# The element-wise products and sums of the GpSimd engine, cut into instructions of one 128 x 256 tile

## The chip, the core and the metric

The kernel runs on one NeuronCore of a Trainium2 chip. The time is that of one execution on the device, in microseconds (us). The core's engines run at the same time and wait for each other through semaphores: PE (TensorE, matrix products), DVE (VectorE), ACT (ScalarE), POOL (GpSimd) and SP (SyncE, which here issues all transfers).

## What is computed

The input is `x` (8192 rows of 256 columns: 128 graphs of 64 nodes) and one 64 x 64 adjacency matrix for each graph. `D` is 256.

```python
h = relu(layernorm(x))
for l in range(3):                                   # the graph network
    scores = leaky_relu(h @ a_i[l] + (h @ a_j[l]).T + b[l])    # of each pair of nodes
    attn = softmax(where(mask, scores, -inf))
    h1 = layernorm(h + attn @ h) * g1[l] + beta1[l]
    ff = gelu(h1 @ W1[l] + b1[l]) @ W2[l] + b2[l]    # 256 -> 1024 -> 256
    h = layernorm(h1 + ff) * g2[l] + beta2[l]
x = x + h
r = relu(layernorm(x))
out = x + r + r @ Wl + counts_of_labels @ bias       # counts from the adjacency matrix
```

The products by W1 and W2 are made as three products of float16 halves (high by high, high by low, low by high), so every operand has a high half and a low half, which is the remainder.

## The kernel before

The rows are worked in 16 groups of 512. A group is `R` = 4 tiles of 128 partitions x 256 columns, so a buffer of a group (`h`, `y`, `hb`, `xs`, `x2`, `x_again`) holds 128 x 1024 float32 values. A group goes through the three layers, and one layer of one group is a unit. The 48 units stand in a fixed order (`ORDER`), in which in the steady part every third unit is the last layer of a group. `body(j)` is written once for each engine, and is the slot of unit `j`. In one slot the engines work on several units: `s` = j+2 (scores), `w` = j+1 (mixing and first layer norm), `now` = j (the 8 chunks `c` of the feed-forward part), `v` = j-1 (its end and second layer norm), `a2` and `a3` = j-2 and j-3 (the last map, only where the unit ends its group). Every engine goes through its own instructions in program order.

Inside a slot, for the chunks c = 0 to 7:

- PE makes the first product into `ps_h` (L914, three buffers), ACT the gelu (L594) and the high half `act_hi` (L598), DVE the low half `act_lo` (L861), PE the second product (L927) three chunks later. The first product of a chunk waits for the `act_lo` of three chunks before, which frees its buffer.
- DVE makes the dots of the scores at c = 0 and 1 (L742, eight products with a sum over 256 columns, of two tensors in SBUF), `u` at c = 2 (L758), `y` at c = 3 (L770). The statistics of `y` end in `var` (L724) and `neg_mean` (L725), each 128 x 4. `h_lo` (L796) comes at c = 5. In slots where `a2` ends its group DVE also makes `r_lo` (L802) at c = 4 and the one-hot labels (L813, onto the tile printed as `stage`), four at c = 5 and four at c = 6. PE's count products (L1004) at c = 7 need all eight. Such a slot is called an ending slot below.
- ACT normalises `u` to `h` (L586, L612) and `y` to `xn` (L631, four tiles), with the scale and shift that POOL makes (L486, L488).
- POOL's work in a slot, in this order: `diag` (L507), in a slot behind an ending unit `x_again` + beta2 (L513), the scale and shift of the first layer norm, `hb` = h x g1 over 1024 columns (L525), the scale and shift of the second layer norm, `hb` + c1 over 1024 columns (L531), and then twice `xn` x g2 (L548) and the sum with beta2 or `x_again` (L552), over 512 columns each.

The body of that last part reads:

```python
for i in range(2):
    half_rows = slice(2 * i, 2 * i + 2)
    pool.wait_ge(xn_ready, v.done(R, R // 2 * (i + 1)))
    nc.gpsimd.tensor_tensor(to[:, half_rows, :], xn[:, half_rows, :], rows_of(g2_r, v.p, 2), ALU.mult).then_inc(xg_ready, 1)
    pool.wait_ge(xg_ready, v.done(2, i + 1))
    nc.gpsimd.tensor_tensor(to[:, half_rows, :], to[:, half_rows, :], rest[:, half_rows, :], ALU.add).then_inc(x_ready, 1)
```

`rows_of` repeats a row of 256 columns over the tiles, with a step of zero.

Of the kernel before, what the change touches and what calls it, by code (L numbers as in the profile page):

```python
# [32 lines left out]
ALU = mybir.AluOpType  # L33
# [3 lines left out]
P = 128  # L37
N = 64
D = 256
# [3 lines left out]
L = 3  # L43
LABELS = 16
LO = 32
R = 4
# [70 lines left out]
def gnn_block(nc, x, adj, adjt_g, attn_w, attn_b, w1, b1, w2, b2, g1, g1_row, beta1, beta1_row, g2, beta2, wl, lab, out):  # L117
# [7 lines left out]
    with ctx:  # L125
# [64 lines left out]
        h = u  # L190
# [171 lines left out]
        def _(sp):  # L362
# [34 lines left out]
            def body(j):  # L397
# [27 lines left out]
                if v.ends():  # L425

                    n = v.group()
                    wait(sp, x_ready, Unit(j - 2).done(2, 2))
                    sp.dma_start(x_again[:, :, :], x_g[n]).then_inc(x_again_loaded, 16)
                    wait(sp, adjt_h_ready, n)  # L430
                    for s in range(2):
                        sp.dma_start(adjt_in[s * N:(s + 1) * N, :], adjt_g[n]).then_inc(adjt_loaded, 16)
# [24 lines left out]
        def _(pool):  # L457
# [22 lines left out]

            def rows_of(tile, l, tiles=R):
                return tile[:, l, :].unsqueeze(1).to_broadcast([P, tiles, D])

            def scale_and_shift(ln, done, value):
# [5 lines left out]
            def body(j):  # L490
# [18 lines left out]
                if v.ends():  # L509

                    g = v.group()
                    pool.wait_ge(x_again_loaded, g * 16 + 16)
                    nc.gpsimd.tensor_tensor(x_again[:, :, :], x_again[:, :, :], rows_of(beta2_r, L - 1), ALU.add).then_inc(x_again_ready, 1)  # L513
                if a2.ends():
# [7 lines left out]
                if w.there():  # L522
                    pool.wait_ge(h_ready, w.done(R, R))
                    wait(pool, y_ready, upto(v, 2))
                    nc.gpsimd.tensor_tensor(hb[w.j % 2][:, :, :], h[:, :, :], rows_of(g1_r, w.p), ALU.mult).then_inc(hg_ready, 1)  # L525
                if v.there():
                    pool.wait_ge(y_var, v.done(2, 2))
                    scale_and_shift(LN_Y, y_rstd, v.done(2, 1))
                if w.there():
                    pool.wait_ge(hg_ready, w.done(1, 1))  # L530
                    nc.gpsimd.tensor_tensor(hb[w.j % 2][:, :, :], hb[w.j % 2][:, :, :], rows_of(c1_r, w.p), ALU.add).then_inc(hb_ready, 1)  # L531
                if j < TURN and j == 1:

                    pool.wait_ge(rows_scaled, 2)
                if v.there():


                    if v.p < L - 1:
                        to, rest = xs[X_OF[v.following().j]], rows_of(beta2_r, v.p)

                        wait(pool, u_ready, X_FREED[v.following().j] * R)
                    else:
                        to, rest = x2[v.group() % 2], x_again[:, :, :]
                        wait(pool, result_ready, (v.group() - 1) * 2)
                    for i in range(2):
                        half_rows = slice(2 * i, 2 * i + 2)
                        pool.wait_ge(xn_ready, v.done(R, R // 2 * (i + 1)))
                        nc.gpsimd.tensor_tensor(to[:, half_rows, :], xn[:, half_rows, :], rows_of(g2_r, v.p, 2), ALU.mult).then_inc(xg_ready, 1)  # L548
                        pool.wait_ge(xg_ready, v.done(2, i + 1))
                        if v.p == L - 1 and i == 0:  # L550
                            pool.wait_ge(x_again_ready, v.group() + 1)
                        nc.gpsimd.tensor_tensor(to[:, half_rows, :], to[:, half_rows, :], rest[:, half_rows, :], ALU.add).then_inc(x_ready, 1)  # L552

# [113 lines left out]
        def _(dve):  # L667
# [59 lines left out]
            def body(j):  # L727
                a3, a2, v, now, w, s, e = (Unit(j + i) for i in (-3, -2, -1, 0, 1, 2, 3))
                for c in range(C):
                    if c == 0 and j == -2:  # L730
                        dve.wait_ge(attn_in, 16 * 2)
                    if c in (0, 1) and s.there():

                        if s.p == 0:
                            dve.wait_ge(in_ready, s.group() * R + R // 2 * (c + 1))
                        else:
                            dve.wait_ge(x_ready, s.previous().done(2, c + 1))
                        for r in HALVES[c]:
                            for i in range(2):

                                wait(dve, dots_ready, s.done(2 * R, 2 * r + i - 1))
                                nc.vector.tensor_tensor_reduce(dots_junk[:, i, :], xs[X_OF[s.j]][:, r, :], attn_r[:, s.p, i, :], 1.0 / SA,  # L742
                                                               attn_b_r[:, s.p:s.p + 1] if i == 0 else 0.0, ALU.mult, ALU.add,
                                                               s_ij[:, s.j % 2, i, r:r + 1]).then_inc(dots_ready, 1)
                    last_step = c == 1 and a2.ends()
                    if last_step:

                        dve.wait_ge(x_ready, a2.done(2, 2))
                        statistics(LN_LAST, x2[a2.group() % 2], last_stats)
                    mix_step = c == 2 and w.there()  # L750
                    if mix_step:

                        wait(dve, hg_ready, w.done(1))
                        dve.wait_ge(inv_ready, w.done(1, 1))
# [9 lines left out]
                    if tail_step:  # L764

                        dve.wait_ge(hb_ready, v.done(1, 1))
                        wait(dve, xg_ready, v.done(2))
                        for i in range(2):
# [130 lines left out]
        def _(pe):  # L899
# [36 lines left out]
            def body(j):  # L936
                a3, a2, v, now, w, s, e = (Unit(j + i) for i in (-3, -2, -1, 0, 1, 2, 3))
                for c in range(C):
# [14 lines left out]
                    if c == 1 and w.there():  # L953
# [4 lines left out]
                        else:  # L958
                            pe.wait_ge(x_ready, w.previous().done(2, 2))
                        wait(pe, u_ready, w.done(R))  # L960
# [99 lines left out]
```

## Time and profile before

| what | us |
|---|---|
| median of 3 runs (lowest, highest) | 1511.09 (1509.57, 1513.84) |
| the profiled execution, its own time | 1511.14 |
| its span (first to last instruction) | 1509.4 |
| PE busy | 1313.7 |
| DVE busy | 1287.7 |
| ACT busy | 997.4 |
| POOL busy | 740.9 |

An execution's time is a little longer than its span, by 1.7 us here. Busy time counts an instruction from its start to its end, also where it stands still within, so an instruction that waits for something after its start shows as a longer one. Idle time of an engine is shown with what ended it, the releaser. The mean granted share of TensorE's clock over the execution was 0.956.

### The profile page before, as it was taken

The page shows a single profiled execution, that of the slowest core. Times are in us where ns is not written, and L with a number is a line of the kernel's source. Part 1 is how long each engine was busy: PE and PEld are TensorE (multiplying, and loading weights), DVE is VectorE, ACT ScalarE, POOL GpSimd, SP SyncE. Part 2 cuts the span into 40 slices and gives each one's busy share as a digit, 9 for nine tenths or more (in the row PEclk, how much of TensorE's full clock was granted, in tenths as well). Part 3 has the DMA queues.
Part 4 walks back from the last instruction along what each step waited for, and adds up shares of the span by engine and source line. Part 5 has one row for each costly group of instructions (what it writes and reads, how often), then busy time and mean ns, then how long its engine had stood idle before and what let it go on. Part 6 is the DMA issues. An engine that isn't in the chain of part 4 may idle for free.

```text
span 1509.4 us, 24171 instructions
## 1 busy us (share of the span) xinstructions
PE 1313.7 (87%) x8256; PEld 867.6 (57%) x8256; DVE 1287.7 (85%) x3496; ACT 997.4 (66%) x1613; POOL 740.9 (49%) x627
## 2 busy tenths in 40 slices
PE   5798988888899898979798897988989799799894
PEld 4565655555556465646466564755646466466562
DVE  6889888889989898889989889798999888888753
ACT  3667767766857685757857576686767757766642
POOL 2434545545535453645635465454645535635632
PEclk9999999999999999989999998999989999999997
DMA  7120111212221221212211131212212111111322
GB/s 251 33 56 19 29 42 40 48 38 54 49 54 36 63 40 33 69 29 64 45 47 35 28 81 28 64 24 55 63 32 57 35 29 42 37 29 35 64 63 76
DMA packets 177481, 76.18 MB, mean 50 GB/s; under 512 B 145968, under 2 KB 173648, under 8 KB 177360
## 3 DMA queue, kind: packets, MB, share of 16 engines
q1 hardware_dynamic: 177360, 74.66, 21.0%
q8 instruction: 65, 1.06, 0.3%
q14 instruction: 56, 0.46, 0.1%
HBM read 32.69 MB, written 8.39 MB: 27 GB/s over the span
## 4 chain that ended last, share of the span: by engine, by line
DVE 34%; PE 27%; ACT 22%; issue 9%; POOL 5%; DMA 3%; SPq 0%; ACTq 0%; DVEq 0%; POOLq 0%
PE ps_h L914 9%; PE ps_f L927 9%; DVE dots_junk L742 7%; DVE act_lo L861 6%; DVE stage L813 5%; ACT ps_h L594 4%; DVE stats L715 4%; ACT y L631 3%; DVE u L758 3%; ACT L594 3%; ACT L626 2%; ACT h_hi L618 2%; PE ps_a L1004 2%; PE ps_a L989 2%; ACT act_hi L598 2%
## 5 line engine op out<-in xcount | busy, mean ns | idle before, releaser
L914 PE MATMUL ps_h<-ht,w_hi 128*128 128x512 f16 x1536 | 472.3, 390 | 81.0 <-DVE act_lo L861 75.5
L927 PE MATMUL ps_f<-w_hi,act_hi 128*128 128x256 f16 x1536 | 424.2, 276 | 50.4 <-DVE y L770 50.4
L594 ACT ACTIVATE ps_h<-ps_h,b_f 128x512 f32<-128x512 f32 x384 | 251.0, 654 | 321.9 <-PE ps_h L914 319.9
L927 PE MATMUL ps_f<-w_lo,act_hi 128*128 128x256 f16 x1536 | 423.8, 276 | 0.0
L927 PE MATMUL ps_f<-w_hi,act_lo 128*128 128x256 f16 x1536 | 423.7, 276 | 0.0
L861 DVE SCALAR_TENSOR_TENSOR act_lo<-ps_h,act_hi 128x512 f16<-128x512 f32 x384 | 261.6, 684 | 114.2 <-ACT act_hi L598 110.4
L914 PE MATMUL ps_h<-ht,w_lo 128*128 128x512 f16 x768 | 298.7, 389 | 0.0
L486 POOL TENSOR_TENSOR rstd<-var,half 128x4 f32<-128x4 f32 x128 | 146.2, 1142 | 271.0 <-DVE neg_mean L725 271.0
L914 PEld LDWEIGHTS ps_h<-ht,w_hi 128*128 128x128 f16 x1536 | 147.8, 99 | 200.4 <-DVE act_lo L861 90.6
L598 ACT ACTIVATE act_hi<-ps_h 128x512 f16<-128x512 f32 x384 | 229.3, 597 | 12.2
L927 PEld LDWEIGHTS ps_f<-w_hi,act_hi 128*128 128x128 f16 x1536 | 151.9, 99 | 110.8 <-issue 68.7
L525 POOL TENSOR_TENSOR hb<-u,g_r 128x1024 f32<-128x1024 f32 x48 | 112.8, 2350 | 161.4 <-ACT u L612 161.4
L927 PEld LDWEIGHTS ps_f<-w_lo,act_hi 128*128 128x128 f16 x1536 | 152.0, 99 | 47.6 <-issue 1.1
L927 PEld LDWEIGHTS ps_f<-w_hi,act_lo 128*128 128x128 f16 x1536 | 152.1, 99 | 19.3
L914 PEld LDWEIGHTS ps_h<-ht,w_lo 128*128 128x128 f16 x768 | 76.9, 100 | 96.0 <-issue 9.4
L531 POOL TENSOR_TENSOR hb<-hb,c_r 128x1024 f32<-128x1024 f32 x48 | 117.3, 2443 | 0.2
L507 POOL TENSOR_TENSOR diag<-delta,s_ij 128x256 f32<-128x256 f32 x48 | 29.4, 612 | 176.2 <-DVE s_ij L742 173.5
L548 POOL TENSOR_TENSOR xs<-y,g_r 128x512 f32<-128x512 f32 x64 | 82.1, 1282 | 65.2 <-ACT y L631 65.2
L742 DVE CUSTOM_DVE_ANT_0 dots_junk<-xs,attn_r,attn_b_r 128x256 f32<-128x256 f32 x192 | 114.0, 594 | 0.0
L586 ACT ACTIVATE u<-u,shift,rstd 128x256 f32<-128x256 f32 x96 | 52.4, 593 | 85.3 <-POOL shift L488 85.1
L631 ACT ACTIVATE y<-y,shift,rstd 128x256 f32<-128x256 f32 x192 | 99.1, 589 | 12.5 <-POOL shift L488 12.5
L742 DVE CUSTOM_DVE_ANT_0 dots_junk<-xs,attn_r 128x256 f32<-128x256 f32 x192 | 106.9, 557 | 0.0
(95 smaller groups left out, 2107.0 us busy)
## 6 DMA issues: line engine op xcount, KB each, us to landing
x_in<-in_x SPq DMA_DIRECT2D x16, 512.0 KB, 4.4
stage<-in_x SPq DMA_DIRECT2D x16, 512.0 KB, 4.3
out<-stage SPq DMA_DIRECT2D x32, 256.0 KB, 2.4
stage<-in_w SPq DMA_DIRECT2D x6, 1024.0 KB, 9.2
adjt_in<-in_adj_t SPq DMA_DIRECT2D x32, 128.0 KB, 3.9
adj_in<-in_adj SPq DMA_DIRECT2D x16, 128.0 KB, 2.7
attn_r<-in_attn_w SPq DMA_DIRECT2D x1, 768.0 KB, 5.2
ht<-h_hi SPq DMA_TRANSPOSE x48, 3.0
```

The lines of the kernel that those rows point to most:

```text
L486: nc.gpsimd.tensor_tensor(rstd[:, ln, :], var[:, ln, :], half[:, :], ALU.pow).then_inc(done, 1)
L525: nc.gpsimd.tensor_tensor(hb[w.j % 2][:, :, :], h[:, :, :], rows_of(g1_r, w.p), ALU.mult).then_inc(hg_ready, 1)
L531: nc.gpsimd.tensor_tensor(hb[w.j % 2][:, :, :], hb[w.j % 2][:, :, :], rows_of(c1_r, w.p), ALU.add).then_inc(hb_ready, 1)
L548: nc.gpsimd.tensor_tensor(to[:, half_rows, :], xn[:, half_rows, :], rows_of(g2_r, v.p, 2), ALU.mult).then_inc(xg_ready, 1)
L594: nc.scalar.activation(held[:, :], held[:, :], ACT.Gelu, bias=b1_f[:, now.p, c:c + 1], scale=1.0 / (SA * SW)).then_inc(act_ready, 1)
L598: nc.scalar.activation(act_hi[:, c % RING, :], held[:, :], ACT.Copy, scale=SA).then_inc(act_hi_ready, 1)
L631: nc.scalar.activation(xn[:, r, :], y[:, r, :], ACT.Identity, bias=shift[:, LN_Y, r:r + 1], scale=rstd[:, LN_Y, r:r + 1]).then_inc(xn_read ...
L742: nc.vector.tensor_tensor_reduce(dots_junk[:, i, :], xs[X_OF[s.j]][:, r, :], attn_r[:, s.p, i, :], 1.0 / SA, attn_b_r[:, s.p:s.p + 1] if i ...
L813: one = nc.vector.tensor_scalar(onehot[:, l, :], adjt_h[:, :], labels[:, l:l + 1], None, ALU.is_equal)
L861: nc.vector.scalar_tensor_tensor(out=act_lo[:, chunk % RING, :], in0=ps_h[(of.j * C + chunk) % HELD][:, :], scalar=SA, in1=act_hi[:, chunk ...
L914: mm = nc.tensor.matmul(ps_h[(v.j * C + c) % HELD][:, :], a[:, v.p, k, c * P:(c + 1) * P], ht[v.j % 2][:, b, :, k, :], start=(k == 0 and n ...
L927: mm = nc.tensor.matmul(ps_f[r // 2][:, r % 2, :], a[:, c % RING, r * P:(r + 1) * P], b[:, v.p, c, :], start=(c == 0 and r % 2 == 0 and n ...
```

## The change

Each product and sum of POOL over 1024 columns (L513, L525, L531) becomes four instructions of 256 columns, and each one over 512 columns (L548, L552) becomes two. The broadcast view `rows_of` goes. The semaphores `x_again_ready`, `hg_ready`, `hb_ready`, `xg_ready` and `x_ready` count four tiles for a unit where they counted one or two, and those who wait for them wait for the same data as before. A product of `xn` now waits for its own tile and not for two. What the other engines issue is not changed.

```diff
@@ SP
-                    wait(sp, x_ready, Unit(j - 2).done(2, 2))
+                    wait(sp, x_ready, Unit(j - 2).done(R, R))
@@ POOL
-                    nc.gpsimd.tensor_tensor(x_again[:, :, :], x_again[:, :, :], rows_of(beta2_r, L - 1), ALU.add).then_inc(x_again_ready, 1)
+                    for r in range(R):
+                        nc.gpsimd.tensor_tensor(x_again[:, r, :], x_again[:, r, :], beta2_r[:, L - 1, :], ALU.add).then_inc(x_again_ready, 1)
...
-                    nc.gpsimd.tensor_tensor(hb[w.j % 2][:, :, :], h[:, :, :], rows_of(g1_r, w.p), ALU.mult).then_inc(hg_ready, 1)
+                    for r in range(R):
+                        nc.gpsimd.tensor_tensor(hb[w.j % 2][:, r, :], h[:, r, :], g1_r[:, w.p, :], ALU.mult).then_inc(hg_ready, 1)
...
-                    pool.wait_ge(hg_ready, w.done(1, 1))
-                    nc.gpsimd.tensor_tensor(hb[w.j % 2][:, :, :], hb[w.j % 2][:, :, :], rows_of(c1_r, w.p), ALU.add).then_inc(hb_ready, 1)
+                    pool.wait_ge(hg_ready, w.done(R, R))
+                    for r in range(R):
+                        nc.gpsimd.tensor_tensor(hb[w.j % 2][:, r, :], hb[w.j % 2][:, r, :], c1_r[:, w.p, :], ALU.add).then_inc(hb_ready, 1)
...
-                    for i in range(2):
-                        half_rows = slice(2 * i, 2 * i + 2)
-                        pool.wait_ge(xn_ready, v.done(R, R // 2 * (i + 1)))
-                        nc.gpsimd.tensor_tensor(to[:, half_rows, :], xn[:, half_rows, :], rows_of(g2_r, v.p, 2), ALU.mult).then_inc(xg_ready, 1)
-                        pool.wait_ge(xg_ready, v.done(2, i + 1))
-                        if v.p == L - 1 and i == 0:
-                            pool.wait_ge(x_again_ready, v.group() + 1)
-                        nc.gpsimd.tensor_tensor(to[:, half_rows, :], to[:, half_rows, :], rest[:, half_rows, :], ALU.add).then_inc(x_ready, 1)
+                    for r in range(R):
+                        pool.wait_ge(xn_ready, v.done(R, r + 1))
+                        nc.gpsimd.tensor_tensor(to[:, r, :], xn[:, r, :], g2_r[:, v.p, :], ALU.mult).then_inc(xg_ready, 1)
+                        pool.wait_ge(xg_ready, v.done(R, r + 1))
+                        if v.p == L - 1 and r == 0:
+                            pool.wait_ge(x_again_ready, (v.group() + 1) * R)
+                        nc.gpsimd.tensor_tensor(to[:, r, :], to[:, r, :], rest(r), ALU.add).then_inc(x_ready, 1)
@@ DVE, and PE at its wait for x_ready in the same way
-                            dve.wait_ge(x_ready, s.previous().done(2, c + 1))
+                            dve.wait_ge(x_ready, s.previous().done(R, R // 2 * (c + 1)))
...
-                        dve.wait_ge(hb_ready, v.done(1, 1))
-                        wait(dve, xg_ready, v.done(2))
+                        dve.wait_ge(hb_ready, v.done(R, R))
+                        wait(dve, xg_ready, v.done(R))
```

The same place in POOL's program, a plain slot of the steady part, before the change; what stands in brackets is what an instruction waits for:

```order
L486 TENSOR_TENSOR rstd<-var,half 128x4 [waits u_var]
L488 TENSOR_TENSOR shift<-neg_mean,rstd 128x4 [waits u_rstd]
L525 TENSOR_TENSOR hb<-u,g_r 128x1024 [waits y_ready,h_ready]
L486 TENSOR_TENSOR rstd<-var,half 128x4 [waits y_var]
L488 TENSOR_TENSOR shift<-neg_mean,rstd 128x4 [waits y_rstd]
L531 TENSOR_TENSOR hb<-hb,c_r 128x1024 [waits hg_ready]
L548 TENSOR_TENSOR xs<-y,g_r 128x512 [waits xn_ready,u_ready]
L552 TENSOR_TENSOR xs<-xs,beta_r 128x512 [waits xg_ready]
```

and with the change, where the lines have moved by a few numbers:

```order
L483 TENSOR_TENSOR rstd<-var,half 128x4 [waits u_var]
L485 TENSOR_TENSOR shift<-neg_mean,rstd 128x4 [waits u_rstd]
L524 TENSOR_TENSOR hb<-u,g_r 128x256 [waits y_ready,h_ready]
L524 TENSOR_TENSOR hb<-u,g_r 128x256 x3
L483 TENSOR_TENSOR rstd<-var,half 128x4 [waits y_var]
L485 TENSOR_TENSOR shift<-neg_mean,rstd 128x4 [waits y_rstd]
L531 TENSOR_TENSOR hb<-hb,c_r 128x256 [waits hg_ready]
L531 TENSOR_TENSOR hb<-hb,c_r 128x256 x3
L547 TENSOR_TENSOR xs<-y,g_r 128x256 [waits xn_ready,u_ready]
L551 TENSOR_TENSOR xs<-xs,beta_r 128x256 [waits xg_ready]
```

The order of the steps stays. Of the four products of `hb`, and of the four sums, only the first waits for anything, and the other three follow it directly. For `xs` the pair of product and sum comes four times where it came twice, and every sum waits for its own product.

## Rows read from the trace of the kernel before

**Rows 1.** The page, part 1: busy us, share of the span, instructions
```profile
PE 1313.7 (87%) x8256; PEld 867.6 (57%) x8256; DVE 1287.7 (85%) x3496; ACT 997.4 (66%) x1613; POOL 740.9 (49%) x627
```

**Rows 2.** The page, part 4: the chain that ended last, shares by line
```profile
PE ps_h L914 9%; PE ps_f L927 9%; DVE dots_junk L742 7%; DVE act_lo L861 6%; DVE stage L813 5%; ACT ps_h L594 4%; DVE stats L715 4%; ACT y L631 3%; DVE u L758 3%; ACT L594 3%; ACT L626 2%; ACT h_hi L618 2%; PE ps_a L1004 2%; PE ps_a L989 2%; ACT act_hi L598 2%
```

**Rows 3.** One line's POOL instructions: count, ns min/median/max, first and last start, form
```profile
L525 POOL TENSOR_TENSOR hb<-u,g_r x48: 2342/2350/2357, 45.5 to 1420.4; 128x1024 f32<-128x1024 f32 x48
L548 POOL TENSOR_TENSOR xs<-y,g_r x64: 1260/1268/1505, 102.4 to 1377.6; 128x512 f32<-128x512 f32 x64
L507 POOL TENSOR_TENSOR diag<-delta,s_ij x48: 612/612/614, 23.0 to 1383.5; 128x256 f32<-128x256 f32 x48
```

**Rows 4.** Stretch 1284 to 1294, POOL, then ACT: start us, duration us, instruction
```profile
1286.63 1.27 POOL L548 TENSOR_TENSOR x<-y,g_r 128x512 f32<-128x512 f32 x1 [1.59 <-ACT y L631]
...
1289.20 1.26 POOL L548 TENSOR_TENSOR x<-y,g_r 128x512 f32<-128x512 f32 x1
1290.54 1.33 POOL L552 TENSOR_TENSOR x<-x,stage 128x512 f32<-128x512 f32 x1
...
1285.90 1.57 ACT L631 ACTIVATE y<-y,shift,rstd 128x256 f32<-128x256 f32 x3
```

**Rows 5.** Everything, 1114.0 to 1114.2: start us, duration us, instruction
```profile
1112.88 1.42 DVE L813 TENSOR_SCALAR stage<-adjt_h,labels 128x512 f16<-128x512 f16 x1
1112.89 1.26 POOL L552 TENSOR_TENSOR xs<-xs,beta_r 128x512 f32<-128x512 f32 x1
...
1114.11 1.31 POOL L548 TENSOR_TENSOR xs<-y,g_r 128x512 f32<-128x512 f32 x1
```

**Rows 6.** DVE groups by form: count, busy us, mean ns, idle before
```profile
L742 DVE CUSTOM_DVE_ANT_0 dots_junk<-xs,attn_r 128x256 f32<-128x256 f32 x192 | 106.9, 557 | 0.0
...
L813 DVE TENSOR_SCALAR stage<-adjt_h,labels 128x512 f16<-128x512 f16 x128 | 102.6, 862 | 0.6
L796 DVE SCALAR_TENSOR_TENSOR h_lo<-u,h_hi 128x1024 f16<-128x1024 f32 x48 | 80.6, 1679 | 18.6 <-ACT h_hi L618 18.6
L724 DVE TENSOR_SCALAR var<-mv 128x4 f32<-128x4 f32 x128 | 80.4, 628 | 4.4
```

**Rows 7.** DVE, one line's instructions: count, ns min/median/max
```profile
L813 DVE TENSOR_SCALAR stage<-adjt_h,labels x128: 337/349/2324, 349.3 to 1491.5; 128x512 f16<-128x512 f16 x128
L724 DVE TENSOR_SCALAR var<-mv x128: 169/171/1418, 6.7 to 1483.7; 128x4 f32<-128x4 f32 x128
L725 DVE TENSOR_SCALAR neg_mean<-mv x128: 154/160/165, 6.8 to 1483.8; 128x4 f32<-128x4 f32 x128
```

**Rows 8.** DVE, stretch 1288 to 1295
```profile
1289.28 1.47 DVE L742 CUSTOM_DVE_ANT_0 dots_junk<-xs,attn_r,attn_b_r 128x256 f32<-128x256 f32 x1
...
1290.68 1.48 DVE L742 CUSTOM_DVE_ANT_0 dots_junk<-xs,attn_r 128x256 f32<-128x256 f32 x1
...
1292.49 0.41 DVE L742 CUSTOM_DVE_ANT_0 dots_junk<-xs,attn_r 128x256 f32<-128x256 f32 x1
```

**Rows 9.** Stretch 1101 to 1108: POOL, then DVE
```profile
1102.73 2.34 POOL L525 TENSOR_TENSOR hb<-u,g_r 128x1024 f32<-128x1024 f32 x1 [3.35 <-ACT u L612]
...
1103.71 1.40 DVE L724 TENSOR_SCALAR var<-mv 128x4 f32<-128x4 f32 x1
...
1105.09 1.21 DVE L802 TENSOR_TENSOR r_lo<-stage,r_hi 128x1024 f16<-128x1024 f32 x1
```

**Rows 10.** The chain of waits, 1087 to 1127: start us, us, what
```profile
1108.41 3.11 DVE stage L813 x4
...
1112.12 4.80 DVE stage L813 x4
```

**Rows 11.** Who waited for whom: us in total, times, longest us
```profile
DVE act_lo L861 <- ACT act_hi L598: 110.4, 69, 5.7
...
ACT y L631 <- POOL shift L488: 12.5, 2, 11.0
...
DVE stats L715 <- POOL x L552: 1.7, 2, 1.3
```

More of the change, by code:

```diff
@@ L479, in _ @@
             pool.wait_ge(masks, MASK_STEPS)
-            def rows_of(tile, l, tiles=R):
-                return tile[:, l, :].unsqueeze(1).to_broadcast([P, tiles, D])
             def scale_and_shift(ln, done, value):
@@ L538, in body @@
                     if v.p < L - 1:
-                        to, rest = xs[X_OF[v.following().j]], rows_of(beta2_r, v.p)
+                        to, rest = xs[X_OF[v.following().j]], lambda r: beta2_r[:, v.p, :]
                         wait(pool, u_ready, X_FREED[v.following().j] * R)
                     else:
-                        to, rest = x2[v.group() % 2], x_again[:, :, :]
+                        to, rest = x2[v.group() % 2], lambda r: x_again[:, r, :]
                         wait(pool, result_ready, (v.group() - 1) * 2)
-                    for i in range(2):
-                        half_rows = slice(2 * i, 2 * i + 2)
-                        pool.wait_ge(xn_ready, v.done(R, R // 2 * (i + 1)))
-                        nc.gpsimd.tensor_tensor(to[:, half_rows, :], xn[:, half_rows, :], rows_of(g2_r, v.p, 2), ALU.mult).then_inc(xg_ready, 1)
-                        pool.wait_ge(xg_ready, v.done(2, i + 1))
-                        if v.p == L - 1 and i == 0:
-                            pool.wait_ge(x_again_ready, v.group() + 1)
-                        nc.gpsimd.tensor_tensor(to[:, half_rows, :], to[:, half_rows, :], rest[:, half_rows, :], ALU.add).then_inc(x_ready, 1)
+                    for r in range(R):
[5 more added lines that the diff above has]
+                        nc.gpsimd.tensor_tensor(to[:, r, :], to[:, r, :], rest(r), ALU.add).then_inc(x_ready, 1)
             program(body)
@@ L746, in body @@
                     if last_step:
-                        dve.wait_ge(x_ready, a2.done(2, 2))
+                        dve.wait_ge(x_ready, a2.done(R, R))
                         statistics(LN_LAST, x2[a2.group() % 2], last_stats)
@@ L751, in body @@
                     if mix_step:
-                        wait(dve, hg_ready, w.done(1))
+                        wait(dve, hg_ready, w.done(R))
                         dve.wait_ge(inv_ready, w.done(1, 1))
@@ L958, in body @@
                         else:
-                            pe.wait_ge(x_ready, w.previous().done(2, 2))
+                            pe.wait_ge(x_ready, w.previous().done(R, R))
                         wait(pe, u_ready, w.done(R))
```

## The prediction, made before the changed kernel ran

> **What bounds the kernel now.** I read the shares of busy time first. DVE is busy for 85% of the span, PE for 87%, ACT for 66%, and POOL, whose work is changed, for 49% [rows 1]. None is near full, so I went to the chain that ended last: PE, DVE and ACT lines alternate on it, and two DVE lines stand high, the dots L742 with 7% and the one-hot labels L813 with 5% [rows 2]. POOL's products do not stand among its costly lines. If POOL's durations were all that changes, little would follow.
>
> The rows by line show why more can. L813 takes 337 ns at least and 862 ns in the mean, 2324 ns at most [rows 6, 7]. `var` L724 takes 169 ns at least, 628 in the mean and 1418 at most [rows 6, 7]. The same instruction on the same shape does not vary by eight times through its own work. Side by side in time the two engines explain it: `var` starts at 1103.71, inside L525, which runs from 1102.73 to 1105.07, and ends at 1105.11 [rows 9]. The two slow dots at 1289.28 and 1290.68 (1.47 and 1.48 us, against 0.41 for one at 1292.49 [rows 8]) each end 0.29 us after a POOL instruction does: those end at 1290.46 and 1291.87 [rows 4]. So **a DVE instruction of these kinds stands still until the POOL instruction in flight ends**. L861, L758 or L715 are not of these kinds. The longest wait never passes one POOL instruction: L813's 2324 less 337 is 1.99 us, below L525's 2.35 [rows 3, 7]. The Trainium skill says the same of the cause, in "SBUF — State Buffer", section "Who interferes with whom": a VectorE instruction with two inputs in SBUF or in a two-port mode and a GpSimd instruction that reads SBUF lock each other out, each for a whole instruction.
>
> How much is this? Over the minimum, L813 loses 128 x (862 - 337) = 67 us, L724 128 x (628 - 169) = 59, L742's second form 192 x (557 - 410) = 28 and its first some 23, h_lo L796 48 x (1679 - 1210) = 23 (its unhindered time taken as that of L802, of the same size) [rows 6 to 9]: 200 us of DVE's 1287.7. Part of it is covered: DVE itself waits 110 us for ACT's act_hi in 69 places [rows 11].
>
> **What a piece costs.** No plain product over 256 columns is in the trace. 1024 columns take 2350 ns and 512 take 1268 [rows 3], so 512 columns more cost 1082 ns and a piece is 1268 - 541 = 727 ns. `diag`, which has 256 columns but reads its operands with steps of zero, takes 612 [rows 3]: that is the bound from below. Above I take 800, the line's value and one more gap between a product and its sum (1290.54 - 1289.20 - 1.26 = 0.08 us [rows 4]). I use 727, since the changed operands are plain. A POOL instruction that waits for nothing starts 0.04 us before the end of the one ahead (L548 at 1114.11, L552 until 1114.15 [rows 5]), so pieces follow each other at 0.69 us, and a product and its sum take 0.81 + 0.69 = 1.50.
>
> - `hb`: three gaps of 0.69 and 0.73 make 2.79 us for each of L525 and L531, against 2.35: +0.44.
> - `xs`: four pairs end 3 x 1.50 + 0.81 + 0.73 = 6.04 us after the start, now 5.24 (1286.63 to 1291.87 [rows 4]). The start comes about 0.5 earlier, since one tile of `xn` is waited for and not two (ACT makes three in 1.57 us [rows 4]). So the last `xs` is 0.3 later.
> - POOL's busy time: 112 instructions of 1024 columns (48 + 48 + 16) gain 0.56 each, 192 of 512 columns gain 0.19: +98 us, to about 840. It had half the span idle.
>
> **What a wait costs then.** It would be a quarter if each waiting DVE instruction met one POOL instruction. Where DVE issues several of these kinds in a row, it doesn't: the first gets in between two pieces, the next piece starts in the meantime, and the second DVE instruction waits for that. The trace has this pattern already with the long ones. L813 starts at 1112.88, waits for L552 to end at 1114.15, ends at 1114.30; L548 has begun at 1114.11, loses some 0.05 us (1.31 against 1.26) and holds the next L813 [rows 5]. So in a run of them DVE's pace is one instruction for each POOL piece, about 0.74 us (0.69 and 0.05).
>
> 1. **One-hot labels.** 13 of the 16 groups meet POOL's work (in the last three POOL is idle there). Of L813's 102.6 us those three take about 2.3 each, at a pace of 0.26 x 8 plus the tail, which leaves (102.6 - 7) / 13 = 7.4 us for a group, in line with 3.11 + 4.80 of one [rows 6, 10]. With pieces: 8 x 0.74 = 5.9. That is 1.5 less for 13 groups, 19 us. All of it lies on the chain up to PE's count products, which need the last label.
> 2. **Dots.** The 28 us of the second form are 26 held dots at 1.07 us, and with some 22 of the first form they make 48, in about 32 slots: 16 with two as in [rows 8] and 16 with one. POOL's remaining work of 2.6 us at 1289.28 lets two dots through now, four with pieces, while it ends 0.3 later: 0.8 - 0.3 = 0.5 less in the first kind, 0.3 in the second, 13 us, of which I take half to be on the chain (L742's 7% [rows 2] is some 106 us, of about 200 that all dots take): 7 us.
> 3. **var, neg_mean, r_lo.** Pieces of L525 would end at 1103.46, 1104.15, 1104.84 and 1105.52 [rows 9]. `var` from 1103.71 gets in at 1104.15 and not at 1105.07. But neg_mean, never over 165 ns [rows 7] since POOL has so far waited for it, would now be held by the third piece, and in an ending slot r_lo by the fourth: it starts at 1105.5, now at 1105.09. That is a loss of 0.4 in 13 slots, 5 us. In plain slots act_lo stands between and DVE has slack before ACT: nothing.
> 4. **h_lo.** Its 23 us are waits for L531, each of up to 1.8 us; with pieces they are 0.5 or so and 7 us in all. That is 16 us less of DVE's time, of which I count a third, 5 us, since h_lo stands just before the places where DVE waits for ACT. Waits of the same kind on smaller lines I leave out.
> 5. **POOL's own path.** The scale and shift of `y` come 0.44 later, and ACT's `xn` waited for it only twice [rows 11]. The last `xs` is 0.3 later, and DVE waited for it for 1.7 us in all [rows 11]. At the end of the kernel nothing else covers POOL: +2 us.
>
> Sum: -19 - 7 + 5 - 5 + 2 = **-24 us, so 1511.1 - 24 = 1487** against the profiled execution (1511.14, its median of three runs being 1511.09, so both serve).
>
> With a piece of 612 ns the pace falls to 0.62: the labels give 13 x 8 x 0.12 = 12 us more, term 3 is nothing, and `xs` ends 0.9 us earlier, which in 32 slots, half on the chain, is 14 us more on the dots: 1487 - 12 - 5 - 14 = 1456. With 800 ns the pace is 0.81: the labels give 7 less, the dots nothing, term 3 costs 10: 1487 + 7 + 7 + 5 = 1506.
>
> **The rivals.**
>
> *A: every wait shrinks to the rest of one piece.* If the DVE instruction that follows is let through before the next piece takes hold, a held instruction loses 0.36 us in the mean where it lost 1.0 to 2.0. L813 has 5% of the chain, some 80 of its 102.6 us, and L742 half of its time, so I take 60% of the 200 us, 120, to be on it; about two thirds of that goes: 78 us less, 1433. For it speaks that the first four L813 of [rows 10] took 3.11 us, one long wait and three free ones; but there POOL had nothing ready, and against it stands [rows 5], where the next one is held at once. The Trainium skill's rule of whole-instruction locks, by itself, halves or quarters each wait in this way.
>
> *B: the pieces of a run let nothing in.* The three that wait for nothing start before the one ahead has ended. If a DVE instruction must wait for the whole run, L724 (held some 45 times: 59 us at 1.3) and the first label of 13 groups wait 0.44 longer, neg_mean and the rest as now: 0.44 x 58 = 26 us less what is hidden, and POOL's sum before `xs` lies 0.44 later, so some +12 us: 1523, **slower**. It decides from the point at which a held DVE instruction's duration passes one piece. The Trainium skill gives a reason, in "GPSIMD Engine Reference", section "Instruction dispatch": each of the cores starts the next instruction as soon as its own share is done. Against it is [rows 5] again: L548 waited for nothing, began 0.04 us early, and L813 got in all the same.
>
> *C: the time won on DVE goes into waits for ACT and PE.* For it are the 110 us that DVE waits for act_hi [rows 11]. Then -5 to +5: 1511. Against it, the labels lie on a stretch without such a wait [rows 10].
>
> *D: the code does not do what it says.* The order of the steps is the same and only the number of instructions grows, so I give this nothing.
>
> **How the numbers follow.** Forecast (1487, its own range 1456 to 1506) 0.60; A 0.15; B 0.11; C 0.14. About 0.3% (4.5 us) is what a measurement of this kernel can tell from no change. The forecast gives 0.58 to faster and 0.02, its upper edge, to the same; A is faster, B slower; C is split into 0.04, 0.08 and 0.02. Faster 0.77, same 0.10, slower 0.13. The range for 8 in 10 takes in the forecast's and reaches to A on one side and into C on the other: 1440 to 1513.
>
> **What would show it.** Right: a POOL piece at 0.73 us; L813 in an ending slot with nearly every instruction at 0.7 to 0.85 us and none over 1.1, eight of them in about 5.9 us; neg_mean with durations of 0.8, which it never had; more dots held, each for less; L724's mean at 0.35 to 0.45; POOL busy for 840 us. A DVE maximum of 2.8 us or more on L724 would show B, L813's mean under 0.55 would show A. If L813 and the dots change as said and the span doesn't, it is C, and DVE's wait for act_hi will have grown. The forecast is wrong if the span is within 5 us of before, or if a piece takes over 0.8.

## The result

The changed kernel takes 1437.49 us (median; 1435.02 to 1437.56), the kernel before 1510.33 in the runs beside it. The ratio is 0.951, 95% interval 0.949 to 0.953. So it is 73 us faster where 24 were forecast, and 2.5 us outside the range. The page of the changed kernel, busy time and the chain by line:

```profile
PE 1291.4 (90%) x8256; PEld 864.9 (60%) x8256; DVE 1206.2 (84%) x3496; ACT 996.4 (69%) x1613; POOL 864.5 (60%) x1155
...
DVE dots_junk L741 8%; PE ps_h L913 7%; PE ps_f L926 7%; DVE act_lo L860 7%; DVE stats L714 5%; ACT ps_h L593 4%; DVE u L757 4%; ACT y L630 4%; DVE stage L812 3%; POOL rstd L483 3%; ACT act_hi L597 3%; ACT L593 3%; ACT L625 2%; PE ps_a L988 2%; ACT h_hi L617 2%
```

POOL is busy for 864.5 us (740.9 before) and DVE for 81 us less. The one-hot labels, now L812, fall from 5% of the chain to 3%, PE's products from 9% each to 7% [rows 2]. Most lines of the changed file are one lower than before, POOL's sum of `hb` is L531 in both.

The pieces cost what was forecast, and `neg_mean` did not behave as forecast (count, ns min/median/max):

```profile
L524 POOL TENSOR_TENSOR hb<-u,g_r x192: 715/725/1712, 45.7 to 1353.8; 128x256 f32<-128x256 f32 x192
L724 DVE TENSOR_SCALAR neg_mean<-mv x128: 155/161/718, 6.7 to 1411.4; 128x4 f32<-128x4 f32 x128
```

A piece has a median of 725 ns (727 forecast). `neg_mean` was to be held by a piece in every slot; one of 128 was.

The DVE groups that answer to [rows 6]: count, busy us, mean ns:

```profile
L741 DVE CUSTOM_DVE_ANT_0 dots_junk<-xs,attn_r,attn_b_r 128x256 f32<-128x256 f32 x192 | 123.0, 641 | 0.0
L741 DVE CUSTOM_DVE_ANT_0 dots_junk<-xs,attn_r 128x256 f32<-128x256 f32 x192 | 120.9, 630 | 0.0
...
L795 DVE SCALAR_TENSOR_TENSOR h_lo<-u,h_hi 128x1024 f16<-128x1024 f32 x48 | 72.9, 1519 | 28.4 <-ACT h_hi L617 27.3
...
L812 DVE TENSOR_SCALAR stage<-adjt_h,labels 128x512 f16<-128x512 f16 x128 | 58.4, 518 | 0.6
...
L723 DVE TENSOR_SCALAR var<-mv 128x4 f32<-128x4 f32 x128 | 35.0, 274 | 4.4
```

The labels fall from 862 to 518 ns, `var` from 628 to 274, `h_lo` from 1679 to 1519. The dots, which were to lose time, gained it: 557 and 594 ns before, now 630 and 641, 23 us more in all. More of them meet a piece, each for less.

To see where the 73 us are, I took as a slot the time from one first `u` (L758, now L757) to the next. 12 of the 47 hold both runs of labels. They took 33.4 us in the mean before and take 28.3 now: 60 us. The 35 others went from 27.7 to 27.5: 9 us. So most of the gain is in the ending slots, 5 us in each. Here is POOL in such a slot, of the changed kernel (start us, duration us; the last of a merged row's pieces ends it):

```profile
1049.55 3.76 POOL L524 TENSOR_TENSOR hb<-u,g_r 128x256 f32<-128x256 f32 x4 [3.35 <-ACT u L611]
1053.28 2.21 POOL L483 TENSOR_TENSOR rstd<-var,half 128x4 f32<-128x4 f32 x1
1055.57 0.20 POOL L485 TENSOR_TENSOR shift<-neg_mean,rstd 128x4 f32<-128x4 f32 x1
1055.73 3.16 POOL L531 TENSOR_TENSOR hb<-hb,c_r 128x256 f32<-128x256 f32 x4
1058.85 0.77 POOL L547 TENSOR_TENSOR xs<-y,g_r 128x256 f32<-128x256 f32 x1
```

and DVE beside it:

```profile
1050.53 0.46 DVE L723 TENSOR_SCALAR var<-mv 128x4 f32<-128x4 f32 x1
1050.90 0.15 DVE L724 TENSOR_SCALAR neg_mean<-mv 128x4 f32<-128x4 f32 x1
1050.97 1.76 DVE L801 TENSOR_TENSOR r_lo<-stage,r_hi 128x1024 f16<-128x1024 f32 x1
...
1053.25 1.21 DVE L795 SCALAR_TENSOR_TENSOR h_lo<-u,h_hi 128x1024 f16<-128x1024 f32 x1
...
1054.83 1.14 DVE L812 TENSOR_SCALAR stage<-adjt_h,labels 128x512 f16<-128x512 f16 x4
...
1056.49 2.55 DVE L812 TENSOR_SCALAR stage<-adjt_h,labels 128x512 f16<-128x512 f16 x4
```

Against the kernel before, its row for L531 is what to look at:

```profile
1105.26 1.91 POOL L486 TENSOR_TENSOR rstd<-var,half 128x4 f32<-128x4 f32 x1 [0.18 <-DVE neg_mean L725]
1107.25 0.85 POOL L488 TENSOR_TENSOR shift<-neg_mean,rstd 128x4 f32<-128x4 f32 x1
1108.05 2.53 POOL L531 TENSOR_TENSOR hb<-hb,c_r 128x1024 f32<-128x1024 f32 x1
```

Before, the product of `hb` began at 1102.73 [rows 9] and the sum at 1108.05, 5.3 us later, 0.36 us **ahead** of the first label at 1108.41 [rows 10]. Now the product begins at 1049.55 and the sum at 1055.73, 6.2 us later and 0.9 **behind** the first label at 1054.83. The product moved it. Its four pieces last 3.76 us, where the whole one took 2.34 and four pieces that nothing holds would take 2.8: `r_lo` gets in between the third and the fourth and holds the fourth. The scale and the shift behind it did not move it. The scale (L483) does stand still for `h_lo`, 2.21 us, but before, it stood still for `r_lo` (1.91 us) and the shift for `h_lo` (0.85 us), and the two together take 0.3 us less now. DVE meanwhile is 0.4 us earlier: the first label comes 5.28 us after the product's start, 5.68 before. So four labels pass unheld in 1.14 us (3.11 or 5.19 before), and the second four meet pieces: 2.55 us here, 3.16 in half of the slots.

The chain of waits shows what stands behind the labels:

```profile
1054.83 1.14 DVE stage L812 x4
...
1056.58 2.48 DVE stage L812 x4
1059.10 1.91 PE ps_a L1003 x8
```

PE's count products take 1.91 us here. Before they took 3.26:

```profile
1116.96 3.26 PE ps_a L1004 x8
```

Here is the first of those before; in brackets is how long TensorE had stood idle ahead of it, and for what. In the slot of the changed kernel that idle time is 0.99 us.

```profile
1116.96 0.62 PE L1004 MATMUL ps_a<-stage,pick 128*48 128x512 f16 x1 [2.73 <-DVE stage L813]
```

The windows of these two stretches, before and after (PE, PEld, DVE, ACT, POOL busy, then the granted clock):

```profile
1116.90:1120.20 3.30, 3.24 (x9) 1.19 (x10) 3.23 (x9) 0.00 (x0) 0.00 (x0) 0.57 0.00 0
```

```profile
1059.10:1061.00 1.90, 1.90 (x9) 0.81 (x10) 1.87 (x6) 1.84 (x5) 1.82 (x3) 1.00 0.66 136
```

Before, TensorE had idled for the labels for 2.73 us, and the granted clock was 0.57 of full in the stretch behind, a mean between the levels of 1.2 and 2.4 GHz; now it is 1.00. The mean of the 112 count products on `ps_a` (of 128) fell from 509 to 396 ns, 11 us of busy time. Over the whole execution the clock went from 0.956 to 0.976.

### The profile page after: what moved, and what is told of

The parts are those of the page before. It is cut to its first block, busy times and chain, and to the rows that moved or that the text cites. A ratio compares the mean times of both kernels' runs of the same rounds, so it can differ in the third digit from the quotient of the medians.

```text
span 1435.5 us, 24699 instructions
## 1 busy us (share of the span) xinstructions
PE 1291.4 (90%) x8256; PEld 864.9 (60%) x8256; DVE 1206.2 (84%) x3496; ACT 996.4 (69%) x1613; POOL 864.5 (60%) x1155
## 4 chain that ended last, share of the span: by engine, by line
DVE 36%; ACT 22%; PE 21%; issue 10%; POOL 8%; DMA 3%; SPq 0%; ACTq 0%; DVEq 0%; POOLq 0%
DVE dots_junk L741 8%; PE ps_h L913 7%; PE ps_f L926 7%; DVE act_lo L860 7%; DVE stats L714 5%; ACT ps_h L593 4%; DVE u L757 4%; ACT y L630 4%; DVE stage L812 3%; POOL rstd L483 3%; ACT act_hi L597 3%; ACT L593 3%; ACT L625 2%; PE ps_a L988 2%; ACT h_hi L617 2%
## 5 line engine op out<-in xcount | busy, mean ns | idle before, releaser
L913 PE MATMUL ps_h<-ht,w_hi 128*128 128x512 f16 x1536 | 466.6, 386 | 29.9 <-DVE act_lo L860 24.6
L913 PE MATMUL ps_h<-ht,w_lo 128*128 128x512 f16 x768 | 295.3, 384 | 0.0
L483 POOL TENSOR_TENSOR rstd<-var,half 128x4 f32<-128x4 f32 x128 | 169.2, 1322 | 195.7 <-DVE neg_mean L724 195.6
L524 POOL TENSOR_TENSOR hb<-u,g_r 128x256 f32<-128x256 f32 x192 | 146.0, 791 | 161.4 <-ACT u L611 161.4
L531 POOL TENSOR_TENSOR hb<-hb,c_r 128x256 f32<-128x256 f32 x192 | 149.6, 809 | 0.2
L741 DVE CUSTOM_DVE_ANT_0 dots_junk<-xs,attn_r,attn_b_r 128x256 f32<-128x256 f32 x192 | 123.0, 641 | 0.0
L741 DVE CUSTOM_DVE_ANT_0 dots_junk<-xs,attn_r 128x256 f32<-128x256 f32 x192 | 120.9, 630 | 0.0
L547 POOL TENSOR_TENSOR xs<-y,g_r 128x256 f32<-128x256 f32 x128 | 99.7, 779 | 17.9 <-ACT y L630 17.9
L551 POOL TENSOR_TENSOR xs<-xs,beta_r 128x256 f32<-128x256 f32 x128 | 103.3, 807 | 10.0
```

Source lines behind the costliest of these rows:

```text
L483: nc.gpsimd.tensor_tensor(rstd[:, ln, :], var[:, ln, :], half[:, :], ALU.pow).then_inc(done, 1)
L524: nc.gpsimd.tensor_tensor(hb[w.j % 2][:, r, :], h[:, r, :], g1_r[:, w.p, :], ALU.mult).then_inc(hg_ready, 1)
L531: nc.gpsimd.tensor_tensor(hb[w.j % 2][:, r, :], hb[w.j % 2][:, r, :], c1_r[:, w.p, :], ALU.add).then_inc(hb_ready, 1)
L547: nc.gpsimd.tensor_tensor(to[:, r, :], xn[:, r, :], g2_r[:, v.p, :], ALU.mult).then_inc(xg_ready, 1)
L551: nc.gpsimd.tensor_tensor(to[:, r, :], to[:, r, :], rest(r), ALU.add).then_inc(x_ready, 1)
L913: mm = nc.tensor.matmul(ps_h[(v.j * C + c) % HELD][:, :], a[:, v.p, k, c * P:(c + 1) * P], ht[v.j % 2][:, b, :, k, :], start=(k == 0 and n ...
```

## The experiments

Two theories stood against each other. **Place:** the gain comes from where POOL's sum falls relative to the labels, in ending slots. **Length:** it comes from each wait being cut to the length of a piece, in all slots. All ratios are against the kernel before, run beside them.

### Which cut does it

`hb_only` cuts the product and the sum of `hb` alone, `prod_only` and `sum_only` one of them, `x_only` the pairs of `xs` and `x2`. The last piece of a run signals in the first three:

```diff
-                    nc.gpsimd.tensor_tensor(hb[w.j % 2][:, :, :], h[:, :, :], rows_of(g1_r, w.p), ALU.mult).then_inc(hg_ready, 1)
+                    for r in range(R):
+                        one = nc.gpsimd.tensor_tensor(hb[w.j % 2][:, r, :], h[:, r, :], g1_r[:, w.p, :], ALU.mult)
+                    one.then_inc(hg_ready, 1)
```

> Only the product and the sum of hb (L525, L531) are cut into four pieces of 256 columns; xs, x2 and x_again keep their long instructions. Before is 1510, the whole change 1437. Theory 1 (POOL is pushed back: between pieces of the product the long two-input instructions of DVE get in, POOL's scale and shift and its sum then begin after the first four labels of an ending slot, so those pass unheld): the product alone does this, so most of the 73 us come here, 1445 to 1460, with the first four labels at 1.14 us. Theory 2 (each wait shrinks in proportion to the POOL instruction it meets, wherever it stands): over 200 us of waits, about half behind hb instructions, so about half of the gain, 1470 to 1480.

> Only the product of hb (L525) is cut into four pieces; the sum and all else stay whole. Theory 1: the sum begins about 0.9 us after the first label, so the first four pass at 1.14 us, and the first of the second four waits for what is left of the whole sum: 1455 to 1475, and the sum L531 starts later behind the product's start (6.2 us, 5.3 before). Theory 2: only the 50 us of waits behind L525 shrink by two thirds: 1485 to 1500.

> Only the sum of hb (L531) is cut into four pieces. Theory 1: the sum still begins before the first label, so all four are held, one for each piece (0.74 us each), as the prediction had it: 1495 to 1508. Theory 2: the 59 us of waits behind L531 shrink by two thirds: 1475 to 1490.

> Only the products and sums of xs and x2 (L548, L552) are cut, into 256 columns; hb and x_again stay whole. Theory 1: the first four labels still meet the whole sum of hb (2.3 us for the first), the second four are held by pieces and not by 512 columns, so 10 to 25 us less than before, 1485 to 1500. Theory 2: half of the gain, 1470 to 1480. The plain slots should not get shorter under either if the dots' burst keeps its length (5.1 to 5.7 us).

| run | us | ratio (interval) | first four labels, us | second four, us |
|---|---|---|---|---|
| before | 1509 | 1 | 3.1 or 5.2 | 1.1 to 5.1 |
| `hb_only` | 1452.84 | 0.962 (0.960 to 0.964) | 1.14 | 2.5 or 4.2 |
| `prod_only` | 1492.48 | 0.988 (0.986 to 0.990) | 1.14 | 4.7 or 5.7, once 2.6 |
| `sum_only` | 1495.01 | 0.990 (0.987 to 0.993) | 2.89 | 2.1 to 5.1 |
| `x_only` | 1481.50 | 0.982 (0.979 to 0.985) | 3.1 to 4.6 | 2.6, once 3.1 |

The pieces of the product alone free the first four labels in all 12 slots, as the theory of place says. But the time hardly follows, 17 us and not the 35 to 55 that place expected, and lies in the range of length (1485 to 1500): the whole sum, and the pairs of 512 columns behind it, now meet the second four. The chain of `prod_only` in one such slot:

```profile
1097.38 1.14 DVE stage L815 x4
...
1099.12 5.65 DVE stage L815 x4
...
1104.81 3.58 PE ps_a L1006 x8
```

`sum_only` is the other half. Its sum begins ahead of the labels and its pieces hold all four, 2.89 us. That is the pace of one label for each piece that the prediction had reckoned (4 x 0.74 = 2.96), and the 14 us it is worth are near the 19 of that term. The two cuts together give 56 us where one by one they give 17 and 14. Place had the 56 (its range for `hb_only` was 1445 to 1460), but gave most of it to the product alone. In fact one cut removes the wait of the first four, and the other keeps it from coming back at the second four.

`x_only` gains 28 us, between the two ranges, with the order of before: the first four labels are held as long as ever (3.9 us in the mean, 4.0 before), and the second four take 2.6 us and not 3.4. So shorter instructions are worth something without a change of order. The labels are some 10 us of it; its ending slots are 16 us shorter in all and the 35 others 7, which place had not expected, and no run shows why.

### The order undone, and the order alone

`labels_after_shift` is the changed kernel with the order of before: the first label waits for POOL's scale and shift, behind which the sum begins.

```diff
                             wait(dve, counted, g)
+                            if v.there():
+                                dve.wait_ge(y_rstd, v.done(2, 2))
```

> The changed kernel with one wait added: in an ending slot the first label waits until POOL's scale and shift of y are done, so that POOL's sum of hb and the labels begin together, as before the change. Theory 1: the first four labels are held by the four pieces (2.9 us, as the run with the sum alone cut shows, after 0.9 us of waiting), so 2.0 to 2.7 us more in each of 12 ending slots: 1460 to 1475. Theory 2: only the 0.9 us of the added wait, 1440 to 1450.

It takes 1479.07 us, ratio 0.980 (0.978 to 0.981), 4 us above the range of place. The first four labels take 2.88 to 2.91 us again. The group of the labels, with the added wait as its idle time:

```profile
L814 DVE TENSOR_SCALAR stage<-adjt_h,labels 128x512 f16<-128x512 f16 x128 | 78.7, 674 | 14.9 <-POOL shift L485 14.9
```

With all cuts in place, this arrangement gives 31 us of gain. It is nearly the one the prediction had in mind, which forecast 24: in its working too the first label came late, some 6.1 us after the product's start (5.68 and the 0.4 of term 3), and here it comes after 6.2. The other 42 us hang on the order of the two, and they include what the added wait itself costs, 0.9 us in each slot and 14.9 in all, as far as that is on the path. So the sum's beginning behind the first four labels is worth some 27 to 42 us, as an estimate.

`sum_after_labels` has nothing cut, and makes POOL's sum wait for the first four labels:

```diff
                     pool.wait_ge(hg_ready, w.done(1, 1))
+                    if a2.ends():
+                        pool.wait_ge(onehot_ready, a2.group() * 2 + 1)
```

> The kernel before, nothing cut, and one wait added: in an ending slot POOL's sum of hb waits until the first four labels are done. Theory 1 (what matters is that the sum no longer begins ahead of the labels): the first four pass at 1.14 us, the second four wait for the rest of the whole sum and for xs (4.7 us, as in the run with the product alone cut), so 1485 to 1500, no instruction having been cut. Theory 2 (only shorter instructions help): no change or slower, 1509 to 1520, since POOL works later.

1503.03 us, 0.995 (0.994 to 0.997), 3 us above the range of place. The wait moves to the second four and takes back nearly all:

```profile
1104.22 1.14 DVE stage L815 x4
...
1105.96 5.93 DVE stage L815 x4
```

`before_sum_last` is the same with the wait for all eight labels (`a2.group() * 2 + 2`), `after_sum_last` adds that wait to the changed kernel.

> The kernel before, nothing cut, and one wait added: in an ending slot POOL's sum of hb waits until all eight labels are done. The labels then take 1.14 us twice at most, as far as POOL is concerned. Theory 1 (the gain is what the labels no longer wait, less what POOL's later xs costs): some 5 us less for the labels and the idle PE behind them in each of 12 slots, against xs that ends 3 us later and meets the dots of the next slot: 1460 to 1490. Theory 2 (shorter instructions are what helps): 1509 or more.

> The changed kernel and the same wait: in an ending slot the pieces of the sum begin after all eight labels. Theory 1: the second four pass at 1.14 and not at 2.5 to 3.2 us, 1.4 to 2.0 us in 12 slots, and xs ends 1.6 us later and meets the dots: 1425 to 1440. Theory 2 (no difference between one place of a wait and another): 1437 or more, since the waits only move.

`before_sum_last` takes 1424.87 us, 0.944 (0.942 to 0.945), and `after_sum_last` 1424.41, 0.943 (0.942 to 0.945). **One added wait, with no instruction cut, gains 84 us, more than the whole change**, and with it in place the cuts are worth nothing that can be measured. DVE and then POOL in `before_sum_last`:

```profile
1048.05 1.14 DVE L815 TENSOR_SCALAR stage<-adjt_h,labels 128x512 f16<-128x512 f16 x4
...
1049.71 1.13 DVE L815 TENSOR_SCALAR stage<-adjt_h,labels 128x512 f16<-128x512 f16 x4
```

```profile
1050.98 2.35 POOL L533 TENSOR_TENSOR hb<-hb,c_r 128x1024 f32<-128x1024 f32 x1 [3.25 <-DVE stage L815]
1053.29 1.27 POOL L550 TENSOR_TENSOR xs<-y,g_r 128x512 f32<-128x512 f32 x1
```

All labels pass unheld. The sum begins 1.3 us after the second run has begun, and `xs` comes later with it. I had expected that to cost more: 1424.87 us lies 35 us below my range, whose low end was 1460. By slots, the ending ones take 28.4 us in the mean, no less than in the changed kernel (28.3), and the others 27.2 (27.5 there, 27.7 before): what this kernel has over the changed one, 13 us, is for the most part in slots without labels. No run separates why. The later `xs` does hold `neg_mean` and dots (the bursts of dots take 264 us in all, 225 before); my reading is that it costs little since the rest of what it meets (statistics, `act_lo`, `u`) does not wait for POOL, but that is not shown.

### Ending slots against all slots

`ending_only` cuts `hb`, `xs` and `x2` only where `a2` ends its group.

```diff
+                    if a2.ends():
+                        for r in range(R):
+                            one = nc.gpsimd.tensor_tensor(hb[w.j % 2][:, r, :], h[:, r, :], g1_r[:, w.p, :], ALU.mult)
+                        one.then_inc(hg_ready, 1)
+                    else:
...
```

> The instructions of hb, xs and x2 are cut in the ending slots alone (in xs two products and then two sums), and whole in all other slots; x_again stays whole. Theory 1: nearly all of the gain is in the ending slots (60 of 74 us by the slots' lengths in the two traces): 1437 to 1455. Theory 2: waits are in all slots (var and the dots above all in plain ones), so a third of the gain at most: 1475 to 1490.

1440.49 us, 0.954 (0.952 to 0.956): within 0.3% of the whole change's ratio, with the cuts in 16 of 48 slots. The theory that shorter waits in all slots make the gain is out. That an instruction's length counts within an ending slot is not, as `prod_only` against `hb_only` shows.

### Finer pieces, and x_again whole

> The changed kernel with every piece cut once more, to 128 columns. A piece should take 727 - 270 = 457 ns (190 ns of it fixed), POOL is busy for 832 x 0.19 = 158 us more. Theory 1: the sum still begins behind the first labels, a held label of the second four waits 0.45 and not 0.74 us, but POOL's stream is 25% longer, reaches further into the dots and holds up the scale and shift: 1430 to 1460, about the same as 256 columns. Theory 2: waits halve again: 1400 to 1425.

`cols128` makes two instructions of 128 columns of every piece:

```diff
-                        nc.gpsimd.tensor_tensor(to[:, r, :], xn[:, r, :], g2_r[:, v.p, :], ALU.mult).then_inc(xg_ready, 1)
+                        for q in HALF_COLS:
+                            one = nc.gpsimd.tensor_tensor(to[:, r, q], xn[:, r, q], g2_r[:, v.p, q], ALU.mult)
+                        one.then_inc(xg_ready, 1)
```

It takes 1477.94 us, 0.979 (0.977 to 0.980), 41 us slower than 256 columns and outside what either theory expected. The second four labels take 1.75 us, and ending slots are shorter (27.4 against 28.3 us). But the 35 others are longer, 28.9 against 27.5. POOL is late for the others (waits, us in total, times, longest), `cols128` first and the changed kernel below:

```profile
ACT u L596 <- POOL shift L486: 128.1, 47, 7.6
...
DVE stats L725 <- POOL x L561: 27.9, 16, 5.4
...
DVE dots_junk L752 <- POOL xs L561: 18.1, 14, 2.3
```

```profile
ACT u L585 <- POOL shift L485: 88.3, 45, 7.6
...
DVE stats L714 <- POOL x L551: 7.3, 4, 3.5
```

ACT waits 40 us more for the scale and shift, DVE 21 more for the `x2` statistics and 18 for `xs` before the dots.

> The changed kernel with x_again's sum (L511) whole again, one instruction of 1024 columns. It stands ahead of the scale and shift that ACT waits for before it makes h. If its length is on ACT's path, 0.42 us come back in up to 16 slots: 1431 to 1437. If DVE's statistics of u, which meet it, weigh more, 1437 to 1445.

> As the run before this one (x_again whole), and the product and sum of hb cut to 128 columns in the ending slots alone. The run with 128 columns everywhere had ending slots of 27.4 us against 28.3, and lost it in the plain ones (28.9 against 27.5), where ACT waited 40 us more for POOL's scale and shift. If that is the cause, this one has the shorter ending slots without the longer plain ones: 1422 to 1432. If finer pieces cost elsewhere, as with xs, it is at 1437 or more.

`again_whole` puts back only the 1024 columns of L511: 1434.79 us, 0.950 (0.948 to 0.952), which the change's own interval does not tell from it. `mixed` is that with `hb` at 128 columns in ending slots alone:

```diff
+            def columns_of(a2):
+                n = 2 if a2.ends() else 1
+                return [slice(i * D // n, (i + 1) * D // n) for i in range(n)]
...
+                        for q in columns_of(a2):
+                            one = nc.gpsimd.tensor_tensor(hb[w.j % 2][:, r, q], h[:, r, q], g1_r[:, w.p, q], ALU.mult)
+                        one.then_inc(hg_ready, 1)
```

1422.19 us, 0.942 (0.941 to 0.943), at the bottom of its range and level with the two kernels that wait for the labels.

## Why the prediction was wrong

The sign held, and so did the cause of the waits: DVE instructions of some kinds stand still behind a POOL instruction, and the labels were the place. The size was out by a factor of three. Point by point:

- **The price of a piece** was right: 725 ns for 727. POOL's busy time rose by 124 us and not by 98. Of the rest, much is time in which POOL itself is held, which the forecast counted once, at 0.05 us a piece: the scale alone is busy for 169.2 us, 146.2 before.
- **Term 1, the labels,** had the right pace and the wrong meeting. A held label takes its piece's time, as `sum_only` shows. But the term took for granted that the sum would begin ahead of them, as in the trace of before, where it was by 0.36 us. It now begins 0.9 us behind. The two runs of labels take 3.7 to 4.3 us for the 5.9 forecast, and L813 has lost 44 us of busy time where the term had 19. The trace of before had one such meeting: in the 13th group the sum begins at 1425.09, 0.9 us behind the first label at 1424.20, and the first four take 1.14 us, the second four 5.72.
- **Term 3 is the step that failed.** It had `neg_mean` held by the third piece and `r_lo` by the fourth, a loss of 0.4 us. In fact `neg_mean` starts at 1050.90, just before the third piece (1049.55 and two spacings of 0.68 are 1050.92), and passes; `r_lo` waits for the third and **holds the fourth**. DVE is 0.4 us earlier, and POOL's product ends 1.4 us later than a whole one for the 0.44 forecast. And the step ended there: it priced what POOL's pieces do to DVE, and not what `r_lo`, of 1.2 us, then does to POOL, nor whom a later POOL meets. `labels_after_shift` prices what was missed at 27 to 42 us. `var` has a mean of 274 ns, below the 0.35 to 0.45 us given as a sign.
- **PE behind the labels** had no term. Before, the count products shown ran at a granted clock of 0.57; the idle time ahead of them and the slower products behind it are part of the 5 us of an ending slot. The labels themselves give 3.4 of these 5 (7.4 us in the mean of the 12 slots before, 4.0 now), the count products at most 0.9 (the 11 us above). How much of the 42 us is the clock was not separated by an experiment. PE's busy time bounds it roughly: the same 8256 products take 1307.2 us in `labels_after_shift`, at a mean granted clock of 0.954, and 1291.4 in the changed kernel, at 0.976.
- **Term 2, the dots,** was wrong in sign for DVE's time (+23 us). The slots in which they stand are still 0.2 us shorter, so the end did not move by it as feared.
- **Term 4, h_lo,** gained 8 us of DVE's time for the 16 forecast, half of the term. **Term 5** was small as said: DVE's wait for `x2` rose from 1.7 to 7.3 us.
- **Rival A** forecast 1433 and so came nearest in time, and its sign came too: L813's mean of 518 ns is under the 0.55 us that was to show it. Its reason is not what the runs show. It wanted shorter waits everywhere, and `ending_only` has nearly the whole gain from cuts in a third of the slots; it wanted a held label to lose less, and half of the labels are not held at all, while `sum_only` has the held ones at one for each piece. Its 1433 was near by luck. **B** is out: no hold of `var` passes one piece. **C** is out.
- The range's low end was set by a cheaper piece and by A, and had no case in which the two engines' order changes.

In "SBUF — State Buffer", section "Who interferes with whom", the Trainium skill says that whichever is issued first has the shared ports for its whole instruction. The trace agrees for POOL's products and sums: `neg_mean`, started just ahead of a piece, takes 0.15 us, and in `before_sum_last`, started 0.03 us behind one, it takes that one's time:

```profile
1054.63 1.27 POOL L554 TENSOR_TENSOR xs<-xs,beta_r 128x512 f32<-128x512 f32 x1
...
1054.66 1.27 DVE L727 TENSOR_SCALAR neg_mean<-mv 128x4 f32<-128x4 f32 x1
```

So a few hundredths of a microsecond decide between 0.15 and 1.27 us. The recorded starts do not tell it to the last hundredth: the L813 at 1112.88 starts 0.01 us ahead of L552 and is held all the same [rows 5]. POOL's scale is another case. In the slot shown it is in flight until 1055.49, and the first two labels, from 1054.83 on, pass inside it unheld; before, 33 of the 48 `h_lo` start some 0.5 us into a scale, and none of these takes more than 1.21 us. What the forecast should have drawn from the rule is that it works in both directions.

## What to carry to other kernels

Where two engines lock each other out for whole instructions, draw both streams on one axis through the whole slot, with the holds in both directions, before pricing a change of either; a sum of waits over a trace assumes that the meetings stay. Ask first whether the meeting can be avoided: one wait that put POOL's sum behind the labels gave more than cutting every instruction, and it left the cuts with nothing to gain. Here, cutting finer paid only as long as the fixed part of each piece did not make the cutting engine late for others: 128 columns everywhere cost 41 us against 256, and in the ending slots alone, for `hb`, they gained 13.

## What the runs showed of the hardware

- A waiting DVE instruction gets in between two POOL instructions that wait for nothing and follow each other directly, and the next POOL instruction is held for its length: `r_lo` (1.2 us) stretched the four pieces of a product from 2.8 to 3.76 us.
- A POOL instruction of 4 columns is held as well: the scale, 1.01 us by itself, took 2.21 us while `h_lo` ran. It did not hold DVE in turn: the labels that started while it ran took their shortest time, 0.35 us each.
- A POOL product over 128 columns has a minimum of 445 ns in `cols128`, over 256 columns 715, over 1024 columns 2342: about 175 ns fixed and 2.1 ns for a column.
